# Attention with three buffers for the pieces of Wo and two for the weight sums, in place of two and three

**Profiler page.** How to read it: one execution, slowest core, us unless ns; L and a number is a source line. 1 busy time by engine, 2 the same in 40 slices (tenths; PEclk the granted TensorE clock), 3 DMA queues, 4 the chain that set the end, 5 groups by cost and what they waited for, 6 DMA issues and landing times. The chain is left out here.

```text
span 2346.2 us, 31772 instructions; the slowest of 8 cores (2323.6 to 2346.2 us)
## 1 busy us (share of the span) xinstructions
PE 1983.2 (85%) x11804; PEld 1095.8 (47%) x11804; DVE 1552.5 (66%) x1564; ACT 748.7 (32%) x875; POOL 220.8 (9%) x340
## 2 busy tenths in 40 slices
PE   1355266879797898999999999999999796999997
PEld 1343244768686743444444444444444342344443
DVE  6787577657575746776767676767888577545542
ACT  3443367546464511233333333332111353000000
POOL 0000000000000000011111011100110121111110
PEclk9677687989898999999999999999999899999998
DMA  8888988899999699988888888887775488645551
GB/s 222 279 285 268 227 225 194 203 222 209 205 213 205 159 330 337 319 286 287 293 290 295 295 295 290 287 288 259 264 263 181 163 281 275 245 188 193 208 212 47
DMA packets 94042, 573.98 MB, mean 245 GB/s; under 512 B 11202, under 2 KB 11458, under 8 KB 37186
## 3 DMA queue, kind: packets, MB, share of 16 engines
q1 hardware_dynamic: 46546, 327.61, 40.7%
q0 software_dynamic: 46192, 240.15, 37.8%
q10 hardware_dynamic: 1152, 4.19, 0.4%
HBM read 579.25 MB, written 48.23 MB: 267 GB/s over the span
## 5 line engine op out<-in xcount | busy, mean ns | idle before, releaser
L1354 PE MATMUL pu<-xnT 128*128 128x512 bf16 x2048 | 452.5, 379 | 0.0
L1354 PE MATMUL pg<-xnT 128*128 128x512 bf16 x2048 | 452.5, 379 | 0.0
L201 DVE TENSOR_REDUCE ppcol<-ppv 128x1 f32<-128x2048 f32 x116 | 263.0, 2280 | 79.7 <-DMA ppv<-wgu 79.7
L1354 PEld LDWEIGHTS pu<-xnT 128*128 128x128 bf16 x2048 | 200.5, 98 | 241.6
L1354 PEld LDWEIGHTS pg<-xnT 128*128 128x128 bf16 x2048 | 200.3, 98 | 241.2
L911 PE MATMUL pw<-xnT 128*128 128x256 bf16 x2048 | 258.6, 282 | 58.6 <-DMA xnT<-wo 31.3
L1561 PE MATMUL pd<-k,wdt 128*128 128x512 bf16 x1056 | 234.6, 384 | 17.3 <-DVE hq L1634 11.5
L1370 ACT ACTIVATE xnT<-hst 128x1024 f32<-128x1024 f32 x60 | 63.4, 1057 | 562.3 <-DVE hst L1445 562.3
L911 PEld LDWEIGHTS pw<-xnT 128*128 128x128 bf16 x2048 | 200.8, 101 | 88.7 <-issue 62.0
L1561 PEld LDWEIGHTS pd<-k,wdt 128*128 128x128 bf16 x1056 | 104.4, 99 | 145.6 <-issue 24.2
L1394 DVE TENSOR_SCALAR xnT<-wgu_i 128x2048 bf16<-128x2048 int32 x128 | 157.1, 1227 | 22.9 <-DVE wgu_i L1389 22.5
(11 more groups left out here) (228 smaller groups left out, 2367.1 us busy)
## 6 DMA issues: line engine op xcount, KB each, us to landing
ppv<-wgu SPq DMA_DIRECT2D x128, 1024.0 KB, 9.8
wguf<-wgu SPq DMA_DIRECT2D x128, 1024.0 KB, 7.9
wdf<-wd POOLq DMA_DIRECT2D x76, 1024.0 KB, 9.7
wdf<-wd SPq DMA_DIRECT2D x52, 1024.0 KB, 7.0
xnT<-wo POOLq DMA_DIRECT2D x32, 1024.0 KB, 12.3
h_spill<-hst POOLq DMA_DIRECT2D x60, 512.0 KB, 4.9
hq<-h_spill POOLq DMA_DIRECT2D x60, 512.0 KB, 5.7
xt<-x_tm POOLq DMA_DIRECT2D x16, 1024.0 KB, 8.6
```

Of the source, the lines that this page charges most:

```text
L201: v.reduce_sum(ppcol[:, n:n + 1], pp_v[n % NPV][:], axis=AX.X, apply_absolute_value=True).then_inc(s_ppv, 1)
L1354: mm = t.matmul(heads(bank[:, 512 * th:512 * (th + 1)], 4), wgu_t[k % NWT][:, 128 * c:128 * (c + 1)], k1r4[:, 4 * th:4 * (th + 1), c, :], ...
```

**Starting point.**

| what | value |
|---|---|
| time, median of three runs | 2336.08 us |
| the profiled execution's own time, its span | 2347.76 us, 2346.2 us (slowest of 8 cores, 2323.6 to 2346.2 us) |
| busy in the span: TensorE, VectorE, ScalarE | 85%, 66%, 32% |
| attention on this core | about 391 to 819 us |
| DMA share in 445 to 498 us, in 498 to 552 us | 1.00, 0.86 |
| granted TensorE clock in the same two stretches | 0.96, 0.91 of full |
| sum of one tile of wgu on VectorE | 2280 ns |
| load of a piece of Wo, of a tile of wgu, issue to landing (median) | 12.3 us, 9.8 us |

**Reference program.**

```python
def _L0_attn_ref(h, Wq_c, Wq_up, Wk, Wv, W_comp, q_norm_w, k_norm_w, sink, Wg, Wo):
    ...
    ao = (c_out + sw_out).transpose(0, 2, 1, 3).reshape(b, t, G, H // G * D)
    inter = jnp.einsum('btgf,gfi->btgi', ao, Wg)        # G = 4
    return inter.reshape(b, t, G * INTER) @ Wo

def _quant_weight(w):
    scale = jnp.clip(jnp.mean(jnp.abs(w)), EPS, None)
    wq = jnp.clip(jnp.round(w / scale), -1.0, 1.0) * scale
    return w + jax.lax.stop_gradient(wq - w)
...
xn = _layernorm(x, axis=-1)
x = x + attention(xn) + ffn(xn)     # ffn: bitlinear(silu(a) * b, w_down)
```

**Patch.** Attention gets a third buffer for pieces of Wo. It is the memory of the third buffer of the weight sums, which alternate between the two others while attention runs. `pp_buffer` tells the buffer of a tile and `pp_users` the earlier tiles in the same buffer; before and after attention the sums use three buffers as they did. The load of piece `un` waits for the products of unit `un - 3`, where it waited for those of `un - 2`. The load of a sum's tile waits for the sum two tiles back, where it waited for the one three back.

```diff
--- before.py
+++ after.py
@@ -190,15 +190,24 @@
     s_ppv = sem("s_ppv")
     pp_v = [_sb(ppes, nc, f"ppv{i}", [128, 2048]) for i in range(NPV)]
 
+    def pp_buffer(n):
+        return n % (2 if PPV[2] <= n < PPV[3] else NPV)
+
+    def pp_users(n):
+        return [m for m in range(n) if pp_buffer(m) == pp_buffer(n)]
+
+    def pp_landed(e, n):
+        e.wait_ge(s_plv[pp_buffer(n)], 16 * (len(pp_users(n)) + 1))
+
     def pp_load_v(s, n):
-        if n >= NPV:
-            s.wait_ge(s_ppv, n - NPV + 1)
-        s.dma_start(out=pp_v[n % NPV][:], in_=dram["wgu"][128 * n:128 * (n + 1), :]
-                    ).then_inc(s_plv[n % NPV], 16)
+        if pp_users(n):
+            s.wait_ge(s_ppv, pp_users(n)[-1] + 1)
+        s.dma_start(out=pp_v[pp_buffer(n)][:], in_=dram["wgu"][128 * n:128 * (n + 1), :]
+                    ).then_inc(s_plv[pp_buffer(n)], 16)
 
     def pp_sum_v(v, n):
-        v.wait_ge(s_plv[n % NPV], 16 * (n // NPV + 1))
-        v.reduce_sum(ppcol[:, n:n + 1], pp_v[n % NPV][:], axis=AX.X,
+        pp_landed(v, n)
+        v.reduce_sum(ppcol[:, n:n + 1], pp_v[pp_buffer(n)][:], axis=AX.X,
                      apply_absolute_value=True).then_inc(s_ppv, 1)
 
 
@@ -578,13 +587,13 @@
         sem("s_qt"), sem("s_qe"))
     s_qv, s_msk = sem("s_qv"), sem("s_msk")
     NU = 2 * QT
-    wo_b = [xnT[:, 4096 * i:4096 * (i + 1)] for i in range(2)]
+    wo_b = [xnT[:, 0:4096], xnT[:, 4096:8192], pp_v[2][:].bitcast(BF16)]
     wg_b = [xnT[:, 8192 + 2048 * i:8192 + 2048 * (i + 1)] for i in range(4)]
-    s_wg, s_wo = [sem(f"s_wg{i}") for i in range(4)], [sem("s_wo0"), sem("s_wo1")]
+    s_wg, s_wo = [sem(f"s_wg{i}") for i in range(4)], [sem(f"s_wo{i}") for i in range(3)]
 
     def wo_load(g, un):
-        g.dma_start(out=wo_b[un % 2], in_=dram["wo"][128 * un:128 * (un + 1), :]
-                    ).then_inc(s_wo[un % 2], 16)
+        g.dma_start(out=wo_b[un % 3], in_=dram["wo"][128 * un:128 * (un + 1), :]
+                    ).then_inc(s_wo[un % 3], 16)
 
     def wg_load(g, k):
         g.dma_start(out=wg_b[k % 4], in_=dram["wgt"][128 * k:128 * (k + 1), :]
@@ -680,10 +689,10 @@
                        heads(ptq[u % 2][:], 8)).then_inc(s_qe, 1)
 
             def sum_on_act(n):
-                a.wait_ge(s_plv[n % NPV], 16 * (n // NPV + 1))
+                pp_landed(a, n)
                 if n == PPV[1]:
                     a.wait_ge(s_ppv, n)
-                a.activation(pp_v[n % NPV][:], pp_v[n % NPV][:], AF.Abs,
+                a.activation(pp_v[pp_buffer(n)][:], pp_v[pp_buffer(n)][:], AF.Abs,
                              accum_out=ppcol[:, n:n + 1]).then_inc(s_ppv, 1)
 
             a.activation(k_sq[:], k_f[:], AF.Square).then_inc(s_ka, 1)
@@ -853,7 +862,8 @@
         def _(g):
             for un in range(2, 32):
                 gr, ch = un // 8, un % 8
-                g.wait_ge(s_wm, 4 * (un - 1))
+                if un >= 3:
+                    g.wait_ge(s_wm, 4 * (un - 2))
                 wo_load(g, un)
                 if ch == 0:
                     for ft in range(4):
@@ -902,7 +912,7 @@
                     return
                 un, ft = k // 4, k % 4
                 if ft == 0:
-                    t.wait_ge(s_wo[un % 2], 16 * (un // 2 + 1))
+                    t.wait_ge(s_wo[un % 3], 16 * (un // 3 + 1))
                 if un % 8 == 0:
                     t.wait_ge(s_wg[ft], 16 * (un // 8 + 1))
                 if k >= 2:
@@ -910,7 +920,7 @@
                 for i in range(16):
                     mm = t.matmul(pw[k % 2][:, 0:256],
                                   wg_b[ft][:, 128 * i:128 * (i + 1)],
-                                  wo_b[un % 2][:, 256 * i:256 * (i + 1)],
+                                  wo_b[un % 3][:, 256 * i:256 * (i + 1)],
                                   start=i == 0, stop=i == 15)
                 mm.then_inc(s_wm, 1)
```

**Outcome.** The edit hardly moved the run time (-0.41%).

| | before | after |
|---|---|---|
| time, median of seven runs each | 2336.58 us | 2325.72 us |
| ratio of after to before, 95% interval | | 0.9959 (0.9946 to 0.9971) |
| slowest core of the profiled execution | 2346.2 us | 2328.6 us |
| attention, mean of 8 cores | 423.4 us | 411.6 us |

The kernel is 0.41% faster by that ratio, some 10 us. The time lies beside the forecast of 2326 us, but two terms of that sum did not come out as forecast, as the traces show.

What follows compares the result with a forecast made beforehand. In attention TensorE was taken to set the pace, with transfers stopping it. Waits for Wo -23, for Wg -8 and the weight sums +21 gave -10 us, from 2336 to 2326 us, range 2302 to 2352 us.

Steps and rivals of the forecast that it cites:

- Wo term: Attention: third buffer removes 23 us of TensorE's 31.3 us of waits for Wo; about 8 us stand, as DMA queues stay busy.
- Wg term: Three changes of group in attention: Wo's next piece is out of the way earlier, saving 8 of 27.2 us Wg waits.
- sums' term: Attention: third sum's load takes 8 to 9 us against 7.2; VectorE waits 1.3 us in 16 heads, 21 us passed to TensorE.
- path to the other side: Attention: sums' loads keep 11.1 us, VectorE waits 3.9 us per head, 62 us; even with 31 won back, 2361 us at worst.

**Why the prediction was right in its time and off in its terms.**

The forecast was -23 us of TensorE's waits for pieces of Wo, -8 us of its waits for pieces of Wg and +21 us for the weight sums, -10 us in all: 2326 us. The kernel took 2325.72 us (ratio 0.9959, 0.9946 to 0.9971). The direction was right and so was its reason, fewer waits for transfers against more waits for VectorE. That the time was met within 1 us is luck: the gain at Wo was put 13 us too high and the cost of the sums 11 us too high, and the two errors cancelled.

**The main cause of the gain is the third buffer of Wo.** With three buffers for Wo and three for the weight sums the kernel took 2324.2 us (0.9945, 0.9933 to 0.9957), the same gain as the change within the intervals; with two for the sums and two for Wo it took 2336.11 us (1.0003, 0.9993 to 1.0014), no change. In attention TensorE's waits for Wo fell from 26.7 us in 11 places to 17.0 us in 3 and those for Wg from 24.2 to 14.8 us. Its matmuls took 3.1 us less at a granted clock of 0.95 in place of 0.93, while its waits for VectorE's `o_sw`, the scaled output of a head's window, grew from 9.7 to 20.1 us (means of 8 cores). That is -11.8 us, and attention became 11.9 us shorter.

**The Wo term was mis-sized: 23 us forecast, 9.7 us measured.** The step that failed took the waits for Wo as one sum and let only 8 us of it stand, with no row for these 8 us: the account of the DMA engines over the whole stage (87% busy) does not say which waits stay. The waits were of two kinds. At each of the three changes of group, where four new pieces of Wg are loaded, TensorE waits once for the second piece of Wo of the new group: 17.6 us before and 17.0 us after. In all other places it waited 9.1 us before and nothing after. So the third buffer did all that it could between the changes and nothing at them. The trace before the change had this split: on the slowest core, which the forecast read, 17.1 of the 31.3 us stood at the changes, in three waits of 6.5, 5.2 and 5.4 us. On the slowest cores the waits for Wo fell by 16.9 us, from 31.3 to 14.4 us, which is still under 23 us.

**What holds the waits at a change of group is the place of the load in GpSimd's queue, and what keeps them from being won is the volume.** The second piece of Wo of the new group stands behind four loads of Wg that wait for their buffers one by one; it was asked for at 590.78 us and used at 616.77 us. When it was asked for ahead of Wg's pieces, the waits for Wo fell from 17.0 to 0.0 us, but those for Wg rose by 9.3 us and those for `o_sw` by 10.0 us, and the kernel took 2330.0 us (0.9973, 0.9962 to 0.9983). When the loads of the weight sums were cut to 1/32 at the same order, the waits for Wg fell from 14.8 to 1.3 us but those for Wo only from 17.0 to 10.2 us, and the kernel took 2299.95 us (0.9844, 0.9829 to 0.9858).

**The Wg term came out near: 8 us forecast, 9.4 us measured.** The reason given was that Wo's piece is out of the way earlier. It bears out: the last piece of Wo ahead of Wg's first piece is asked for 14.9 us before it with the change (567.91 and 582.82 us) and was asked for 2.6 us before it without. When a piece of Wo was again asked for 2.6 us ahead of Wg, the waits for Wg were 24.1 us, as before the change. The size of 8 us itself had no row behind it, and the cores differ: on the slowest ones the fall was from 27.2 to 23.5 us only.

**The sums' term was too large: 21 us forecast, at most 10.4 us measured, and less than half of it is the sums'.** The step said that with two buffers the load for a head's third sum takes 8 to 9 us where there are 7.2 us for it, that VectorE so waits some 1.3 us in each of 16 heads, and that each wait passes on to TensorE. The load took 6.9 us in the median in the 13 heads away from a change of group, and 6.7 us in the same place before the change; the 11.1 us from which the forecast came down are the median of all loads of the sums, also those asked for while a piece of Wo is on its way. VectorE waited 12.5 us in all, on few occasions (6 on the slowest core, 4.0 us the longest), 7.4 us of it for third tiles at the three changes of group. With two sum buffers and two Wo buffers VectorE even waited 15.4 us, and the time of the kernel did not move: these waits fell into time in which VectorE would have waited for TensorE. Passing on one for one does occur, as the forecast said, where TensorE is not stopped by a transfer of its own: with Wo's piece asked for first, a wait of 5.80 us for a tile came back as 6.03 us at TensorE.

**What the forecast left out:** TensorE's waits for `o_sw` grow with the gain itself. With three buffers for the sums they were still 16.2 us, against 9.7 us before and 20.1 us with the change. So some 6.5 us of the gain at the transfers turned into a new wait, and about 4 us, not resolved in the kernel's time, are the price of the sums' second buffer. The likely reason is that a stop of TensorE gives VectorE time to get ready: VectorE waited 44.7 us for TensorE's `po` before the change and 19.5 us after (means of 8 cores), and the waits for `o_sw` became more frequent, 19 before and 26 with three buffers for both. Where the transfers stopped TensorE least, with the sums' loads cut, there were 29 of them, and on four cores they came to 18.5 or 18.6 us with none over 1.3 us. No run tries this reason by itself. The forecast also had no term for the clock, which gave 3.1 us back.

The forecast's path to the other side, 2361 us at worst, does not follow from its own terms: 2336 + 62 - 31 is 2367 us. It did not occur, as these loads did not take 11.1 us.

With one piece of Wo asked for earlier, the waits for Wg rose from 14.8 to 24.1 us and VectorE's waits for tiles from 12.5 to 17.0 us. The Trainium skill, "DMA: Bandwidth & Descriptors", section "SWDGE vs HWDGE vs iDMA", says that the queue of GpSimd and those of the other issuing engines share each DMA engine and take turns in it. By that rule a load that is asked for earlier takes turns from the others, and this case's runs agree in that. They do not show turns that let a small load past a large one: a tile of 32 KB asked for 3.0 us behind a piece of Wo landed with it, after 7.2 us.

**What to carry to other kernels.**

Before you price another buffer, sort the waits that it is to remove by where they stand. Here it removed all of the waits that came from a piece asked for one unit late (9.1 us) and none of those of a piece that stands behind other loads in the issuing engine's order (17.6 to 17.0 us). Taking such a wait away by the order alone can hand it on: with the DMA engines at a share of 0.9 the kernel became no faster, and fewer bytes did make it faster.

A helper's buffer can pay for the new one at no cost as long as its loads land within the time between two uses, or its engine has idle time in that place; read that off the landing of that very load, not off the median of all (6.7 against 11.1 us). And when the main engine stops waiting for transfers, count anew how often it waits for its partner, since part of the partner's slack was made of those stops.

**What the runs showed of the hardware.**

Loads that cast from f32 to bf16 took twice the time of plain ones by what they write: with the change the casting queue wrote 37.75 MB in 53.4% of 414 us, 221 us or 5.9 us per MB written, the plain queue 50.33 MB in 36.9%, 153 us or 3.0 us per MB. As the source of a cast load is twice as large, both are 2.9 to 3.0 us per MB read. No run tells apart whether the bytes read or the cast itself makes the time.

A small load waited for a large one that was on its way, though it went by another queue. With the sums' loads cut to 32 KB, on the slowest core, the tiles asked for at 542.9 and 545.6 us both landed at 550.1 us, just behind the piece of Wo that was asked for at 539.9 us and landed at 549.9 us. The tile asked for at 558.5 us, as the piece of Wo before it landed, took 1.7 us. At a change of group, with pieces of Wg and Wo queued, a tile of 32 KB took 11.1 to 13.3 us, and there lie VectorE's 13.3 us of waits. The median of all tiles, 6.0 us against 10.7 us for tiles of 1024 KB in the changed kernel, mixes these. The Trainium skill, "DMA: Bandwidth & Descriptors", section "Anatomy of one DMA — SWDGE (gpsimd) path", gives a fixed part of about 2.0 us for a transfer on GpSimd's path; these loads go by SyncE's queue, and 1.7 us for one with nothing else on its way is near it.
